# Pair two's inputs wait in the places of late weights, the first two pairs' attention divides by exp(-ln) and a Newton step, and the mean's matmul stands behind the down projection

### What does this kernel compute?

```python
def step(carry, kv_t):            # WKV, over 256 tokens, for each channel
    aa, bb, pp = carry
    kt, vt = kv_t
    ww = u + kt
    q = jnp.maximum(pp, ww)
    e1 = jnp.exp(pp - q); e2 = jnp.exp(ww - q)
    y_t = (e1 * aa + e2 * vt) / (e1 * bb + e2)
    ...
x = x + wkv(16, 256, 512, time_decay, time_first, layernorm(x), ctx_2048)
n = layernorm(x)
w_up = dequant4bit(w_up_q, w_up_scale).T          # 512 -> 2048
y1 = n @ w_up + b_up + n @ w_up_lora_a @ w_up_lora_b
x2 = relu(y1)
w_down = dequant4bit(w_down_q, w_down_scale).T    # 2048 -> 512
x = x + x2 @ w_down + b_down + x2 @ w_down_lora_a @ w_down_lora_b
```

### What was edited?

- Places. `up_hi_place`, `up_lo_place` and `dn_hi_place` are F32 views of the weights' memory. The late columns of `up_hi`, of `up_lo` and the late tiles of `dn_hi` hold, until their weights are written, the tokens of pairs 1 and 2 (`tokens1`, `tokens2`), the raw LoRA columns (`cols_raw`) and pair 1's channels (`z1`). So these loads are issued earlier, and not between waits for `x_odd` and `mix`. ACT's `weight_hi` has waits for the readers of these places.
- Division. For units 0, 1 and 2, `invert` on DVE gives way to `seed` on ACT (Ln, then Exp with scale -1) and `refine` on DVE (two operations that give minus the reciprocal; hence the later ADDs of the residual become SUBTRACTs). The loop over the later pairs keeps its reciprocal.
- Order. Unit 2's attention is put between `prepare(9)` and `prepare(13)` and further; all four `normal1` of pair 1 run on DVE (before, two of four on POOL). Unit 1's first denominator stands before unit 0's `norm`, and its first transposes before the `turn_n` of unit 0. PE's `mean(2)` goes from step 13 to step 9 of SECOND and `variance(2)` from behind all steps to step 12; ACT's root and hi splits of unit 2 stand in steps 12 to 14.
- In the loop, `mean(u + 1)` stands behind `down(i - 2)` of step 11, not before it.

```diff
+            up_hi_place = before.enter_context(nc.sbuf_tensor("up_hi_place", [P, KT, HID], F32))
+            up_lo_place = before.enter_context(nc.sbuf_tensor("up_lo_place", [P, KT, HID], F32))
+            dn_hi_place = before.enter_context(nc.sbuf_tensor("dn_hi_place", [P, HT, D], F32))
...
-        cols_raw = x_even[0:LORA, :, :]
+        cols_raw = up_lo_place[0:LORA, :, HID - CUT:]
+        tokens1 = [dn_hi_place[:, HT - 2 * JT + j, :] for j in ALL]
+        tokens2 = [up_hi_place[:, j, HID - CUT:] for j in ALL]
+        z1 = [dn_hi_place[:, HT - JT + c, :] for c in range(KT)]
...
-            sp.wait_ge(nt_done, KT)
-            for j in (0, 1):
-                load_tokens(1, j, x_odd[:, j, :])
...
+            for c in range(KT):
+                load_z(1, c, z1[c])
+            for n in range(14, 16):
                 load_weights(n)
-            sp.wait_ge(bn1_done, JT + 2)
-            for j in (2, 3):
-                load_tokens(1, j, x_odd[:, j - 2, :])
-            for n in range(18, 22):
+            sp.wait_ge(bn1_done, 2 * JT)
+            for j in ALL:
+                load_tokens(2, j, tokens2[j])
+            for n in range(16, 18):
                 load_weights(n)
-            sp.wait_ge(cols_done, CUTS)
...
+            sp.wait_ge(nt_done, KT)
             spread(1, bc_of(1))
...
-            sp.wait_ge(nt_done, 2 * KT)
-            for j in (0, 1):
-                load_tokens(2, j, x_odd[:, j + 2, :])
-            sp.wait_ge(bn1_done, 2 * JT + 2)
-            for j in (2, 3):
-                load_tokens(2, j, x_odd[:, j, :])
...
# ACT
+                if n == 2 * (HT - 2 * JT) + 1:
+                    act.wait_ge(bn1_done, 2 * JT)
+                if n == 2 * (HT - CUTS):
+                    act.wait_ge(bn1_done, 3 * JT)
+                if n % 2 and i >= HT - JT:
+                    act.wait_ge(z1_done, i - (HT - JT) + 1)
...
+            def seed(u, js, c):
...
+                act.wait_ge(den_done, done + 1)
+                nc.scalar.activation(place, of, ACT.Ln).then_inc(log_done, 1)
+                act.wait_ge(log_done, done + 1)
+                nc.scalar.activation(place, place, ACT.Exp, scale=-1.0).then_inc(inv_done, 1)
...
+                if i == 10:
+                    square_high(2)
+                if i == 12:
+                    root_seed(2)
+                if i == 13:
+                    norm_high(2, 0)
+                    norm_high(2, 1)
+                if i == 14:
+                    norm_high(2, 2)
+                    norm_high(2, 3)
...
# DVE
+            def refine(u, js, c):
...
+                dve.wait_ge(inv_done, done + 1)
+                nc.vector.tensor_tensor(of, of, guess, ALU.mult).then_inc(ref_done, 1)
+                dve.wait_ge(ref_done, 2 * done + 1)
+                nc.vector.scalar_tensor_tensor(out=of, in0=of, scalar=-2.0, in1=guess, op0=ALU.add,
+                                               op1=ALU.mult).then_inc(ref_done, 1)
...
+            def normal1(c, rs):
+                dve.wait_ge(bc_in, 16)
+                dve.wait_ge(z_ch[c], 16)
+                nc.vector.tensor_tensor(z1[c], z1[c], rs[:, 0, :], ALU.mult).then_inc(z1_step, 1)
+                dve.wait_ge(z1_step, c + 1)
+                dve.wait_ge(res_done, KT if c < 2 else 2 * KT)
+                nc.vector.tensor_tensor(mix[:, c, :], z1[c], rs[:, 1, :], ALU.add).then_inc(z1_done, 1)
...
+            def finish(u, js, c):
+                sums(u, js, c)
+                refine(u, js, c)
+                numerator(u, js, c, True)
...
             norm(1, SECOND)
+            stats1(3, ALL, tokens2)
             prepare(8)
...
-            stats1(3, ALL, [x_odd[:, j, :] for j in (2, 3)], range(0, 2))
-            prepare(12)
-            normal(2, 0, bc_of(1))
-            normal(2, 1, bc_of(1))
+            finish(2, ALL, 0)
+            normal1(2, bc_of(1))
+            prepare_up(12)
+            normal1(3, bc_of(1))
+            prepare_dn(12)
+            denominator(2, ALL, 1)
             prepare(13)
-            attend(2, 1, 0)
-            stats1(3, ALL, [x_odd[:, j, :] for j in (2, 3)], range(2, 4))
-            for c in range(1, KT):
-                attend(2, 1, c)
+            finish(2, ALL, 1)
...
# PE
-                if i == 13:
+                if i == 9:
                     pe.wait_ge(ones_done, 1)
                     mean(2)
+                if i == 12:
+                    variance(2)
             down(1, SECOND, HT - 2)
             down(1, SECOND, HT - 1)
-            variance(2)
...
-                    if not is_last and i == 11:
-                        mean(u + 1)
...
                         down(u, ALL, i - 2)
+                    if not is_last and i == 11:
+                        mean(u + 1)
```

More of the change, by code:

```diff
@@ L108, in sem @@
             return ctx.enter_context(nc.semaphore(name))
+        with ExitStack() as before:
+            up_hi_place = before.enter_context(nc.sbuf_tensor("up_hi_place", [P, KT, HID], F32))
+            up_lo_place = before.enter_context(nc.sbuf_tensor("up_lo_place", [P, KT, HID], F32))
+            dn_hi_place = before.enter_context(nc.sbuf_tensor("dn_hi_place", [P, HT, D], F32))
         up_hi = sb("up_hi", [P, KT, HID], F32R)
@@ L240, in build @@
         ln1_done = sem("ln1_done")
+        z1_step = sem("z1_step")
+        z1_done = sem("z1_done")
         zd_step = sem("zd_step")
@@ L252, in build @@
         rec_done = sem("rec_done")
+        log_done = sem("log_done")
+        inv_done = sem("inv_done")
+        ref_done = sem("ref_done")
         pasta_done = sem("pasta_done")
@@ L382, in _ @@
             load_v(1, SECOND, 3)
-            for n in range(14, 18):
+            for c in range(KT):
+                load_z(1, c, z1[c])
+            for n in range(14, 16):
                 load_weights(n)
-            sp.wait_ge(bn1_done, JT + 2)
-            for j in (2, 3):
-                load_tokens(1, j, x_odd[:, j - 2, :])
-            for n in range(18, 22):
+            sp.wait_ge(bn1_done, 2 * JT)
+            for j in ALL:
+                load_tokens(2, j, tokens2[j])
+            for n in range(16, 18):
                 load_weights(n)
-            sp.wait_ge(cols_done, CUTS)
[L391 to L394, removed]
+            sp.wait_ge(nt_done, KT)
             spread(1, bc_of(1))
-            for n in range(26, 2 * HT):
+            for n in range(18, 26):
                 load_weights(n)
             load_v(2, ALL, 0)
+            for n in range(26, 28):
+                load_weights(n)
             load_v(2, ALL, 1)
[L400 to L403, removed]
+            for n in range(28, 2 * HT):
+                load_weights(n)
             sp.wait_ge(nt_done, 2 * KT)
-            for j in (0, 1):
-                load_tokens(2, j, x_odd[:, j + 2, :])
-            sp.wait_ge(bn1_done, 2 * JT + 2)
-            for j in (2, 3):
-                load_tokens(2, j, x_odd[:, j, :])
-            sp.wait_ge(zd_done, 2)
-            sp.wait_ge(zp_done, 2)
+            for c in (2, 3):
+                load_channels(1, 1, c)
+            sp.wait_ge(z1_done, KT)
             for c in (0, 1):
-                load_channels(1, 1, c)
-            sp.wait_ge(bn1_done, 3 * JT)
-            for c in (2, 3):
                 load_channels(1, 1, c)
@@ L551, in _ @@
             weight_scale(2)
+            ln1(1, SECOND)
             wkv(0, FIRST, 1)
@@ L571, in _ @@
                     weight_scale(n + 1)
-                if i in (3, 6):
-                    wkv(1, SECOND, (3, 6).index(i) * 2 + 1)
+                if i in (0, 1, 3, 4):
+                    residual(0, FIRST, (0, 1, 3, 4).index(i))
+                if i in (2, 5):
+                    wkv(1, SECOND, (2, 5).index(i) * 2 + 1)
+                if i == 5:
+                    ln1(2, ALL, True)
                 if i == 7:
                     ln2(1, SECOND)
[L576 to L582, removed]
+                if i in (8, 9, 10, 11):
+                    residual(1, SECOND, i - 8)
+                if i == 10:
+                    ln1(3, ALL)
+                if i == 12:
+                    wkv(2, ALL, 0)
                 if i == 14:
-                    normal(2, 2, bc_of(1))
-                    normal(2, 3, bc_of(1))
+                    wkv(2, ALL, 1)
             for i in range(HT):
                 hidden_lo(1, SECOND, i)
[L589 to L592, removed]
+                if i in (1, 4):
+                    wkv(2, ALL, (1, 4).index(i) + 2)
             def pair(p, is_last, stats):
@@ L646, in exp_c @@
                 w = u - 2
-                if c < 2:
-                    act.wait_ge(zd_done, 2 * w + c + 1)
-                else:
-                    act.wait_ge(zp_done, 2 * w + c - 1)
+                if first:
+                    act.wait_ge(z1_done, c + 1)
+                elif c < 2:
+                    act.wait_ge(zd_done, 2 * (w - 1) + c + 1)
+                else:
+                    act.wait_ge(zp_done, 2 * (w - 1) + c - 1)
```

(190 more changed lines are left out.)

60 lines of the change are left out of this document (29 added, 31 removed).

### Where does the old version spend its time?

How to read it: one execution, slowest core, us unless ns; L and a number is a source line. 1 busy time by engine, 2 the same in 40 slices (tenths; PEclk the granted TensorE clock), 3 DMA queues, 4 the chain that set the end, 5 groups by cost and what they waited for, 6 DMA issues and landing times.

```text
span 827.3 us, 10838 instructions
## 1 busy us (share of the span) xinstructions
PE 772.0 (93%) x3740; PEld 638.7 (77%) x3740; DVE 553.3 (67%) x726; ACT 322.4 (39%) x560; POOL 323.2 (39%) x297
## 2 busy tenths in 40 slices
PE   2388979969999999999999999999999999999998
PEld 2387978957878888788878888788878887888886
DVE  7889549967994599548992799549973799430001
ACT  3375643344434433434433433435343432431221
POOL 5356846514532164215432364117431453212221
PEclk9999989998999999999999999999999999999999
DMA  7245543005300521013300530032200600010001
GB/s 239 62 132 153 144 152 102 2 1 179 102 0 1 175 69 36 0 59 119 102 0 0 177 102 0 0 121 94 64 0 0 190 13 0 0 52 0 1 1 51
DMA packets 34605, 55.72 MB, mean 67 GB/s; under 512 B 8112, under 2 KB 9136, under 8 KB 34576
## 3 DMA queue, kind: packets, MB, share of 16 engines
q1 hardware_dynamic: 34576, 55.37, 21.3%
HBM read 46.94 MB, written 8.42 MB: 67 GB/s over the span
## 4 chain that ended last, share of the span: by engine, by line
PE 47%; DVE 29%; issue 9%; DMA 6%; POOL 5%; ACT 2%; SPq 1%; DVEq 0%; POOLq 0%; ACTq 0%
DVE past L922 9%; DVE den L948 8%; PE acc L1294 8%; PE y L1276 8%; PE y L1279 8%; PE acc L1296 8%; PE acc L1295 8%; PE y L1278 8%; DMA vin<-in_ctx_t 3%; DVE past L1016 2%; DVE den L942 2%; DMA scratch<-ln_row 2%; DVE kv L935 1%; DVE past L926 1%; POOL ln_row L478 1%
## 5 line engine op out<-in xcount | busy, mean ns | idle before, releaser
L522 POOL TENSOR_TENSOR h_lo<-relu,h_hi 128x512 fp32r<-128x512 f32 (+1 forms) x137 | 171.8, 1255 | 386.2 <-ACT relu L723 360.7
L717 ACT ACTIVATE h_hi<-y,bias_up 128x512 fp32r<-128x512 f32 (+1 forms) x144 | 92.0, 639 | 357.3 <-PE y L1279 355.7
L1276 PE MATMUL y<-n_hi,up_hi 128*128 128x512 f32 (+1 forms) x576 | 215.2, 374 | 8.7 <-DVE n_lo L1057 6.7
L1294 PE MATMUL acc<-h_hi,dn_hi 128*128 128x512 f32 (+1 forms) x576 | 214.3, 372 | 0.2 <-POOL h_lo L522 0.2
L1279 PE MATMUL y<-n_hi,up_lo 128*128 128x512 f32 (+1 forms) x576 | 214.4, 372 | 0.0
L1278 PE MATMUL y<-n_lo,up_hi 128*128 128x512 f32 (+1 forms) x576 | 214.1, 372 | 0.0
L1296 PE MATMUL acc<-h_lo,dn_hi 128*128 128x512 f32 (+1 forms) x576 | 212.9, 370 | 0.0
L1295 PE MATMUL acc<-h_hi,dn_lo 128*128 128x512 f32 (+1 forms) x576 | 212.5, 369 | 0.0
L1276 PEld LDWEIGHTS y<-n_hi,up_hi 128*128 128x128 f32 x576 | 109.3, 190 | 30.1 <-DVE n_lo L1057 7.1
L1278 PEld LDWEIGHTS y<-n_lo,up_hi 128*128 128x128 f32 x576 | 109.3, 190 | 21.2
L1279 PEld LDWEIGHTS y<-n_hi,up_lo 128*128 128x128 f32 x576 | 109.2, 189 | 20.8
(11 more groups left out here) (136 smaller groups left out, 687.1 us busy)
## 6 DMA issues: line engine op xcount, KB each, us to landing
vin<-in_ctx_t SPq DMA_DIRECT2D x28, 256.0 KB, 4.9
mix<-in_x_t SPq DMA_DIRECT2D x28, 256.0 KB, 3.4
x_odd<-in_x SPq DMA_DIRECT2D x20, 256.0 KB, 3.8
wq_up<-in_q_up SPq DMA_DIRECT2D x16, 256.0 KB, 2.8
wq_dn<-in_q_dn SPq DMA_DIRECT2D x16, 256.0 KB, 2.7
x_even<-in_x_t SPq DMA_DIRECT2D x16, 256.0 KB, 3.3
x_odd<-in_x_t SPq DMA_DIRECT2D x16, 256.0 KB, 3.3
out<-x_even SPq DMA_DIRECT2D x16, 256.0 KB, 5.6
```

The source lines that it names most:

```text
L522: nc.gpsimd.tensor_tensor(h_lo[s][:, part], relu[:, relu_columns(js, i)], h_hi[s][:, part].bitcast(F32), ALU.subtract).then_inc(hlo_done, 1)
L717: nc.scalar.activation(h_hi[s][:, part], y1[i % 2][:, cols], ACT.Relu, bias=bias_up[:, i:i + 1]).then_inc(hhi_done, 1)
L1276: nc.tensor.matmul(y1[i % 2][:, cols], up_hi[:, k, cut], n_hi[:, k, cols], start=(k == 0), stop=False)
L1294: nc.tensor.matmul(bank, dn_hi[:, i, cut], hi, start=begins, stop=False, skip_group_check=js != ALL)
```

### How long did it take before?

| what | value |
|---|---|
| time, median of 3 runs | 829.87 us (829.5 to 830.0) |
| profiled execution | 829.08 us, span 827.3 us, mean granted TensorE clock 0.992 |
| PE busy | 772.0 us (93%) |
| DVE busy | 553.3 us (67%) |
| ACT busy / POOL busy | 322.4 us / 323.2 us |
| reciprocal (L948), 36 of both widths | 107.9 us, mean 2,997 ns |
| chain that ended last, by engine | PE 47%, DVE 29%, issue 9%, DMA 6%, POOL 5% |

### Did it help?

Change in run time: +0.32%.

The changed kernel took 831.53 us (median of 9 runs, 830.64 to 832.44) against 829.50 us of the kernel before in the same comparison: a ratio of 1.0032, 95% interval 1.0021 to 1.0043. The profiled execution has a span of 828.9 us (827.3 before) and a mean granted clock of 0.988.

What follows compares the result with a forecast made beforehand. PE was taken to bound the kernel from unit 2 on, so gains come from its gaps in the first 190 us: 8 + 6 + 3 + 3 = 20 us at most, about 17 after overlap, giving 813 us, range 806 to 820.

Steps and rivals of the forecast that it cites:

- remove the load's wait outright: Near 112 us, DVE's wait for the second pair's token load goes: PE's 5.6 us plus 2.5 of clock, about 8 us.
- The strongest way to the slower side: Weight stage: DVE's longer in-order program stalls weight splits twice as long as the load did, about 834 us; slower 0.04.
- About 3 us from the division where DVE is full: 50 to 90 us: each 1.75 us reciprocal becomes two operations near 0.5, so four give back about 3 us.
- The four first ones pay for the denominator and splits ahead of unit 0's norm: First four replaced reciprocals: their saving mostly pays for the denominator and weight splits now before unit 0's norm.
- The 6.7 us wait goes, net 6 us with a new wait of about 3: At 185 us, PE's wait for the second pair's normalized input goes; ACT's hi splits cost perhaps 3 us; net 6.
- About 3 us from the mean behind the down projection: Moving the mean behind the down projection hides about 3 us of PE's seven waits, 4.1 us in all.

### Why was the prediction wrong?

- The forecast was 813 us (806 to 820), faster with a chance of 0.94. The kernel took 831.5 us, 0.3% slower than before.
- **The main cause is one I had not named: the order of the DMA queue.** The change put the broadcast of the second pair's layernorm statistics ahead of weight load 18, while POOL finishes those statistics at 82.9 us. The queue of DMA issues waits in order, so it sat 12.4 us; load 18 was issued at 85.46 us, ACT waited 11.3 us for it, and PE 10.9 us, and PE's clock was granted at a mean of 0.69 from 90 to 100 us. With nothing changed but the statistics computed two steps earlier on POOL, the kernel took 819.25 us, 12.3 us less, and 1.2% faster than before. With the broadcast two loads further back it took 825.83 us: load 18 then left at 72.75 us, and the queue waited 6.6 us ahead of load 20 instead. The Trainium skill, page "DMA: Bandwidth & Descriptors", section "Anatomy of one DMA — SWDGE (gpsimd) path", says that a semaphore wait of a DMA happens on the issuing sequencer and not in the DMA engines; the trace of this queue, which SyncE issues, agrees, as no issue of any kind leaves it between 70.2 and 83.0 us, though the loads behind the broadcast need nothing from it.
- The step of the forecast that failed is the one that said of the earlier loads: the new places "remove the load's wait outright", about 8 us. It read the queue only for that load. The diff's line that moves the broadcast was there, and I did not ask when its statistics are ready.
- The queue explains 12.3 of the 18.5 us between forecast and measurement. Without its wait 819.25 us would have been just inside the range, and in part by luck, as the terms were off in both directions. That kernel, against the one before in the traces, lost 4.6 us by step 6 of the first sequence and 2.8 from there to the second sequence, then gained 0.8 in the second sequence, 10.6 at the next pair's start and 5.0 in the loop.
- The strongest way to the slower side was put as DVE's longer program stalling the weight splits, for about 834 us. The measured time came near that for another reason. The stall is real but was not the main one. PE's waits for the weights' lo halves rose from 6.6 to 12.2 us. With the statistics computed earlier the first sequence's step 13 still starts at 121.24 us, 12.5 later than before; at step 14, behind the old gap, it is 8.2 later.
- "About 8 us from the removed load's wait": the wait did go (7.6 us of DVE, 5.6 of PE), but the steps around it now hold the second pair's attention and all four of its normalizations. With the statistics computed earlier the second sequence's projection began at 135.47 us, against 128.16 before. Of these 7.3 us, 4.6 were lost by step 6; the stretch from there on, which held the load's wait, became 2.8 us longer where the forecast had it 8 shorter. With the second pair's attention also moved behind the last weight split it began at 126.65 us, but the whole kernel took 818.4 us, about the same, since ACT's seeds then held up hidden tiles. The work was moved and not removed.
- "About 3 us from the division where DVE is full": wrong in sign. With the reciprocal put back into the kernel that has the broadcast two loads further back, step 6 of the first sequence came 2.5 us earlier. DVE's part did shrink, from 1.75 us to 0.61 + 0.48 us (means of the two narrow operations), but Ln and Exp (0.41 and 0.42 us) went into ACT's in-order program between the weights' centring and hi splits; that this is the reason was not tried alone. Over the whole kernel putting the reciprocal back cost 3.0 us, but in the traces only 0.9 of it stands at the start of the second pair's projection. The other 1.9 us come in one later pair, in which both kernels have the same program, so they are not shown to be the division's. The Trainium skill, page "VectorE: DVE Perf Modes", section "First, the fixed hardware budget", says that the reciprocal runs as an iterative divide with a repeat count of 8. The trace does not show how it works inside, but has it at 3.35 us on a wide tile, against 0.68 and 0.69 us for the two operations in its place.
- "The four first ones pay for the denominator and splits ahead of unit 0's norm": they did not quite. The first hidden tile (ACT's `h_hi` of step 0) came 1.8 us later; in the traces of runs that have the same program up to there it came 1.1 to 2.5 later.
- "The 6.7 us wait goes, net 6 us with a new wait of about 3": too small. From the last step of the second sequence to the first hidden tile of the next pair took 16.9 us before and 6.3 after, a gain of 10.6 us. The old wait had also left PE at a mean clock of 0.68 from 180 to 190 us, which is now 1.00. The new wait that I priced at 3 us is there (ACT's hi splits wait 4.4 us for the last up), but PE waits for the hidden tiles behind it only 1.5 us.
- "About 3 us from the mean behind the down projection": right in mechanism, too small. The six intervals from unit 2's first `h_lo` to the last pair's went from 91.1 to 90.3 us each, 5.0 us in all (546.81 to 541.83 us). With the mean put back (the broadcast two loads further back in both) the kernel was 4.5 us slower. The forecast had counted seven waits of 4.1 us; six of them, 3.3 us in all, lie in that stretch, so each stop cost more than its wait.
- The changed kernel's sum by the points along the program: 4.0 us lost by step 6, 9.8 in the queue's gap, 10.0 in steps 7 to 13, then 6.6 gained to the end of the second sequence, 10.6 at the next pair's start and 5.0 in the loop; 1.6 us slower in the profiles' spans.
- Cutting DVE's pieces smaller, one between two weight splits, made the kernel with the earlier statistics 2.8 us slower, not faster: POOL's products then came late, and PE waited 6.3 us for weights that POOL scales. What costs the 4.0 us of steps 0 to 6 is settled only as far as the division's 2.5 us; the rest stays open.

### What carries over to other kernels?

When a wait is moved ahead in an in-order queue, list what stands behind it and ask when the thing waited for is ready, on the profile's time axis; a small transfer of 4 KB that was not ready held up every later weight load for 12.4 us. Moving work into the slack of one engine is a gain only if the other in-order engines that it calls on (here ACT for the seed, POOL for the product) have slack at the same place. Check a wait's removal against the next point where the program must join: here the start of the next pair gained 10.6 us, and the stage before gave up more.

### What was not expected of the hardware?

- A short stop costs more than its wait. Six waits for `sum_lo` of 3.3 us in all cost 5.0 us in the loop; with the mean alone put back, six waits of 3.6 us cost 5.4 (547.2 against 541.8 us). The profile counts the wait from the end of the matmul ahead, but matmuls of 0.39 us start 0.23 us apart when they follow each other, and a stop loses that overlap too. At the stop at 247 us of the kernel before, the mean's first matmul starts 0.97 us after the matmul ahead (246.05 to 247.02) and the next 0.33 us after it: 0.84 us more than twice 0.23, where the view has a wait of 0.57 us.
- A gap costs again through the clock. In the changed kernel it was granted at 0.69 from 90 to 100 us, as the 10.9 us gap ended, and at 0.66 from 130 to 140 us, behind a 3.8 us wait for a split on DVE. With the statistics computed earlier both stretches are at 1.00, and the kernel is 12.3 us faster, 1.4 us more than the 10.9 us wait.
